# Second cross-attention in whole batches: mixing with the values as weights, transposed outputs, and each batch's keys made one batch ahead

## The chip, the cores and the metric

The kernel runs on one core of a Trainium2 chip. A core has the matrix engine (TensorE: PE for its matmuls, PEld for its weight loads), the vector engine (VectorE, DVE), the scalar engine (ScalarE, ACT), GpSimd (POOL) and SyncE (SP) for DMAs. Each engine works through its own instructions in order and waits on semaphores for the others. The metric is device time in microseconds for one execution of the whole program, less is better.

## The reference, cut to what matters

The program is a chain of residual layers on `x` (128 batches of 32 rows of 128 values), with a context of 257 rows per batch: a cross-attention, a self-attention, a mixture of experts, a second cross-attention, another self-attention, a second mixture of experts. The change touches the second cross-attention only:

```python
q_a = rope(heads(lin(x, W_qa, b_qa)));  q_t = rope(heads(lin(x, W_qt, b_qt)))
k_a = rope(heads(lin(ctx, W_ka, b_ka))); k_t = rope(heads(lin(ctx, W_kt, b_kt)))
v_a, v_t = heads(lin(ctx, W_va, b_va)), heads(lin(ctx, W_vt, b_vt))
s_a = einsum('bhtd,bhkd->bhtk', q_a, k_a)
s_t = einsum('bhtd,bhkd->bhtk', q_t, k_t) * sigmoid(gating_factor)
w = softmax(concatenate([s_a, s_t], -1) / sqrt(16), axis=-1)
out = einsum('bhtk,bhkd->bhtd', w, concatenate([v_a, v_t], 2))
x = lin(out, W_o, b_o) + x
```

There are 8 heads of 16 values, and both context inputs are the same 257 rows.

## The kernel before, in words

The function is `cross_attention_two` (from L1480). A tile is 128 rows of `x`, that is 4 batches of 32 rows; there are 32 tiles. The 8 heads stand in two groups of four (`p` = 0 and 1). A unit `u` is one batch and one head group, so a tile has 8 units: `b, p = divmod(u, 2)`. In a unit the rows of a score matrix are 4 heads x 32 queries = 128, the columns 257 keys of kind a and 257 of kind t.

The matrix engine works by small functions. `scores` (L1586) multiplies the widened queries `wide` by the keys `ka` or `kt`, in the two 64-row halves of the array. `turn` (L1601) transposes the probabilities `prob` four times into the bank `ps_t`. `mix` (L1615) multiplies one unit's transposed probabilities, as the weights (`pT`, 128 x 128), by 64 columns of the values `v`, four products into `ps_o`. `keys_a`, `keys_t` (L1646, L1652) each make the keys and their rotated partners of one batch, six products of split fp32r operands, into the banks `ps_x` and `ps_y`. `values` (L1658) makes the values of a batch, six products, into `ps_x`. So `ps_x` is used in turn by keys a, keys t and values, and each must be taken out before the next is made. Once a tile come `turn_x` and `own_q` (the tile's own normed rows and queries), `last_values` (the 257th context row), `turn_last` and `mix_last` (its part of the mixing), `gather` (L1681: selects each head's own columns) and `project` (L1688).

The vector engine takes results out: `rotate` (L2022, two operations per key kind), `maximum` (L2014) for the softmax, `keep_values` (L2032), `keep_last_values` (L2094, tensor `vlb`), `rotate_own` (L2076, four operations on the queries), and `output` (L2101). It also prepares `x` of the tile after next: `weigh` (L2040, tensor `weighed`, 128 x 1024) multiplies eight gathered rows by their shares, `sum_rows` (L2048, `summed`) adds them up, `add_rows` (L2055) adds them to `x`. ScalarE exponentiates (`exp`, L1801) and copies `ps_t` to `pT`. GpSimd finishes the rotations (`add_keys`), widens the queries of kind t, spreads the last values, splits the context and issues the row gathers.

The order of the work is written out by hand in the function `tile` of each engine (matrix engine L1704, ScalarE L1854, GpSimd L1979, vector engine L2164), and the waits are named signals. On the vector engine `weigh` stands behind unit 4, `sum_rows` behind unit 5, `keep_last_values` behind unit 3, and `rotate_own` ahead of the copy of the values in unit 5.

Of the kernel before, what the change touches and what calls it, by code (L numbers as in the profile page):

```python
# [16 lines left out]
P = 128  # L17
B, N, D = 128, 32, 128
M = 257
# [1460 lines left out]
def cross_attention_two(nc, sh, d):  # L1480
# [18 lines left out]
    def col(k):  # L1499
# [3 lines left out]
                f"scored:{UN} maxed:{UN} exped:{UN} kept:{UN} turned:{UN} pT:{UN} mixed:{UN} "  # L1503
                "stats mean log rstd normed z_kept xT_turned xT q_made q_parts qa qt wide_a wide_t last_made "
                "vl_biased vl pl_turned plT mixed_all inv maskinv masked o_made oT projected with_bias done "
# [4 lines left out]
    with ExitStack() as ctx:  # L1510
# [25 lines left out]
        inv, maskinv, om, oT, y = sb("inv", BT, G), sb("maskinv", BT, G, HG), sb("om", BT, H, HD), sb("oT", P), sb("y", D)  # L1536
# [7 lines left out]
        block = ctx.enter_context(nc.Block())  # L1544

# [39 lines left out]
        def _(pe):  # L1585
# [29 lines left out]
            def mix(t, s, u):  # L1615
                b, p = divmod(u, 2)
                pe.wait_ge(S["pT"].sem, S["pT"].upto(t, u + 1))
                pe.wait_ge(S["v"].sem, S["v"].upto(t, b + 1))
                if u == 0:
# [17 lines left out]
            def mix_last(t, s):  # L1637
                pe.wait_ge(S["vl"].sem, S["vl"].upto(t))
                pe.wait_ge(S["plT"].sem, S["plT"].upto(t))
                for p in range(G):  # L1640
                    at = slice(p * GW, (p + 1) * GW)
                    mm = pe.matmul(ps_o[:, :, at], plT[:, p, :], vl[:, s, :, at], start=False, stop=True,
                                   skip_group_check=True)
                mm.then_inc(S["mixed_all"].sem, 1)
# [36 lines left out]
            def gather(t):  # L1681

                pe.wait_ge(S["masked"].sem, S["masked"].upto(t))
                for b in range(BT):
                    mm = pe.matmul(ps_y[:, b * N:(b + 1) * N], om[:, b, :, :], pick, start=True, stop=True)
                mm.then_inc(S["o_made"].sem, 1)

            def project(t):  # L1688
                pe.wait_ge(S["oT"].sem, S["oT"].upto(t))
                pe.matmul(ps_y[:, 0:P], oT[:, :], w("y_o"), start=True, stop=True)\  # L1690
# [13 lines left out]
            def tile(t, s, prev=True, nxt=True):  # L1704
                n = 1 - s
                scores(t, s, 0)
                scores(t, s, 1)
                pe.wait_ge(S["v"].sem, S["v"].upto(t, 1))
                if prev:
                    if S["with_bias"].given(t - 2):  # L1710
                        pe.wait_ge(S["with_bias"].sem, S["with_bias"].upto(t - 2))
                keys_a(t, s, 1)
                if prev:
                    mix(t - 1, n, UN - 2)
                    turn(t - 1, n, UN - 1)
                keys_t(t, s, 1)

                if prev:
                    mix(t - 1, n, UN - 1)
                    turn_last(t - 1, n)  # L1720
                values(t, s, 1)
                if nxt:
                    turn_x(t + 1)

                scores(t, s, 2)
                scores(t, s, 3)
                turn(t, s, 0)
                pe.wait_ge(S["v"].sem, S["v"].upto(t, 2))
                if nxt:
                    pe.wait_ge(S["xT"].sem, S["xT"].upto(t + 1))  # L1730
                keys_a(t, s, 2)
                if prev:
                    mix_last(t - 1, n)
                turn(t, s, 1)
                keys_t(t, s, 2)
                mix(t, s, 0)

                mix(t, s, 1)
                values(t, s, 2)
                if prev:  # L1740
                    gather(t - 1)
                turn(t, s, 2)
                if nxt:
                    if not isinstance(t, int) or t > 0:
                        pe.wait_ge(S["oT"].sem, S["oT"].upto(t - 1))
                    ctx_wait(pe, t + 1, n)
                    last_values(t + 1, n)

                scores(t, s, 4)
                scores(t, s, 5)  # L1750
                pe.wait_ge(S["v"].sem, S["v"].upto(t, 3))
                if prev:
                    pe.wait_ge(S["oT"].sem, S["oT"].upto(t - 1))
                if nxt:
                    pe.wait_ge(S["vl_biased"].sem, S["vl_biased"].upto(t + 1))
                keys_a(t, s, 3)
                mix(t, s, 2)
                turn(t, s, 3)
                keys_t(t, s, 3)

                mix(t, s, 3)
                pe.wait_ge(S["kt_parts"].sem, S["kt_parts"].upto(t, 4))
                if nxt:
                    own_q(t + 1)
                values(t, s, 3)
                turn(t, s, 4)

                scores(t, s, 6)
                scores(t, s, 7)
                pe.wait_ge(S["v"].sem, S["v"].upto(t, 4))  # L1770
                if nxt:
                    pe.wait_ge(S["q_parts"].sem, S["q_parts"].upto(t + 1))
                    keys_a(t + 1, n, 0)
                mix(t, s, 4)
                turn(t, s, 5)
                if nxt:
                    keys_t(t + 1, n, 0)

                mix(t, s, 5)
                if nxt:  # L1780
                    values(t + 1, n, 0)
                turn(t, s, 6)
                if prev:
                    project(t - 1)

            def finish():
                t, s = TILES - 1, 1
                mix(t, s, UN - 2)
                turn(t, s, UN - 1)
                mix(t, s, UN - 1)  # L1790
                turn_last(t, s)
                mix_last(t, s)
                pe.wait_ge(S["with_bias"].sem, S["with_bias"].upto(t - 1))
                gather(t)
# [5 lines left out]
        def _(act):  # L1800
# [14 lines left out]
            def keep_pT(t, s, u):  # L1815
                act.wait_ge(S["turned"].sem, S["turned"].upto(t, u + 1))
                if S["mixed"].given(t, u - 1):
                    act.wait_ge(S["mixed"].sem, S["mixed"].upto(t, u - 1))
# [16 lines left out]
            def keep_oT(t):  # L1835
                act.wait_ge(S["o_made"].sem, S["o_made"].upto(t))
                act.activation(oT[:, :], ps_y[:, 0:P], ACT.Copy).then_inc(S["oT"].sem, 1)
# [8 lines left out]
            def start():  # L1846
# [5 lines left out]
                keep_xT(0)  # L1852

            def tile(t, s, prev=True, nxt=True):  # L1854
                n = 1 - s
                exp(t, s, 0)
                if prev:
                    keep_pT(t - 1, n, UN - 1)
                if nxt:
                    norm_x(t + 1)  # L1860
                exp(t, s, 1)
                if prev:
                    keep_last(t - 1)
                if nxt:
                    keep_xT(t + 1)
                    round_ctx(t + 1, n, 0)
                keep_pT(t, s, 0)
                for u in range(2, UN):
                    exp(t, s, u)
# [1183 lines left out]
```

## Time and profile before

| what | value |
|---|---|
| median of 3 runs | 3265.24 us (3263.58 to 3268.47) |
| the profiled execution | 3269.46 us, its span 3267.7 us |
| PE busy in the span | 2659.8 us (81%) |
| PEld busy | 2173.0 us (67%) |
| DVE busy | 2150.7 us (66%) |
| ACT, POOL busy | 1595.0 us (49%), 1628.3 us (50%) |
| mixing products of this stage (L1625) | 2048 passes, 262.2 us |
| granted PE clock over the span | 0.92 |

### The profile page before, as it was taken

The numbers are of one execution on the slowest core, as the hardware profiler recorded it, in microseconds if no ns is written. First come the engines' busy times: TensorE is split into PE (matmuls) and PEld (weight loads), VectorE is DVE, ScalarE is ACT, GpSimd is POOL, SyncE is SP. The second block draws the span as 40 slices with busy tenths as digits, with TensorE's granted clock in tenths as the row PEclk, the third lists the DMA queues.
The fourth block names the chain that finished last, engine by engine and source line by source line (L and its number), as shares of the span: only waits on it lengthen the run. The fifth ranks groups of instructions, "written<-read, shape, count | busy, mean of one in ns | idle before, by whom it ended". The sixth has DMA issues, their size and how long they took to land. (4 is left out here: it accounts for less than half of the span.)

```text
span 3267.7 us, 85764 instructions
## 1 busy us (share of the span) xinstructions
PE 2659.8 (81%) x28352; PEld 2173.0 (67%) x28352; DVE 2150.7 (66%) x5966; ACT 1595.0 (49%) x4701; POOL 1628.3 (50%) x2714
## 2 busy tenths in 40 slices
PE   7999999996766139977999999999996776677596
PEld 4666666665555039976888888888885665565474
DVE  5777777775898426655677776777765555676444
ACT  5666666665565013332444444444444555666243
POOL 3555555553677730017777777777752221222442
PEclk9999999999888569988999999999998898888798
DMA  2000000000111536641111111111100002000124
GB/s 94 27 19 26 19 26 19 26 20 2 41 51 49 201 106 177 173 141 34 32 35 30 36 36 30 36 36 30 36 20 1 2 0 85 15 15 19 44 60 112
DMA packets 156941, 160.16 MB, mean 49 GB/s; under 512 B 22704, under 2 KB 135728, under 8 KB 155952
## 3 DMA queue, kind: packets, MB, share of 16 engines
q1 hardware_dynamic: 85376, 79.95, 8.6%
q0 software_dynamic: 20736, 42.64, 4.4%
q10 hardware_dynamic: 50608, 34.75, 3.4%
q8 instruction: 123, 2.02, 0.3%
q14 instruction: 98, 0.80, 0.1%
HBM read 103.56 MB, written 53.69 MB: 48 GB/s over the span
## 5 line engine op out<-in xcount | busy, mean ns | idle before, releaser
L1944 POOL DMA_INDIRECT y_picked<-f_ys,idy x256 | 246.2, 962 | 309.4 <-POOLq L98 267.0
L1811 ACT ACTIVATE y_prob<-y_ps_s,y_mx 128x514 f32<-128x514 f32 x256 | 176.5, 689 | 410.2 <-DVE y_mx L2019 410.2
L2332 POOL DMA_INDIRECT f_xs<-acc,f_idx x256 | 265.3, 1036 | 130.5 <-issue 80.7
L1096 ACT ACTIVATE x_prob<-x_ps_s,x_mx 128x289 f32<-128x289 f32 x512 | 253.0, 502 | 98.0 <-DVE x_mx L1339 97.4
L1625 PE MATMUL y_ps_o<-y_v,y_pT 128*128 128x64 f32 x2048 | 262.2, 273 | 10.9 <-DVE y_om L2112 9.0
L1625 PEld LDWEIGHTS y_ps_o<-y_v,y_pT 128*128 128x128 f32 x2048 | 246.9, 191 | 29.2 <-ACT y_pT L1819 28.8
L1339 DVE TENSOR_REDUCE x_mx<-x_ps_s 128x2 f32<-128x578 f32 x256 | 192.9, 754 | 56.8 <-PE x_ps_s L899 56.7
L1819 ACT ACTIVATE y_pT<-y_ps_t 128x512 f32<-128x512 f32 x256 | 152.9, 597 | 149.2 <-PE y_ps_t L1611 146.1
L1894 POOL TENSOR_TENSOR y_ka<-y_ka,y_ka_sin 128x257 f32<-128x257 f32 x128 | 139.1, 1087 | 141.3 <-DVE y_ka_sin L2029 138.2
L1346 DVE COPY x_pT<-x_ps_t 128x512 f32<-128x512 f32 x256 | 175.3, 685 | 46.6 <-PE x_ps_t L913 46.5
L2019 DVE TENSOR_REDUCE y_mx<-y_ps_s 128x1 f32<-128x514 f32 x256 | 176.0, 688 | 27.3 <-PE y_ps_s L1597 25.4
L913 PE MATMUL x_ps_t<-consts,x_prob 128*128 128x128 f32 x1024 | 164.3, 283 | 1.1 <-DVE x_pT L1346 1.1
L83 POOL TENSOR_TENSOR x_px<-x_prob,consts 128x64 f32<-128x64 f32 x256 | 75.0, 293 | 174.5 <-ACT x_prob L1096 172.7
L1611 PE MATMUL y_ps_t<-consts,y_prob 128*128 128x128 f32 x1024 | 159.6, 279 | 0.0
L913 PEld LDWEIGHTS x_ps_t<-consts,x_prob 128*128 128x128 f32 x1024 | 115.1, 144 | 60.8 <-issue 55.7
L2037 DVE TENSOR_TENSOR y_v<-y_ps_x,rows 128x512 f32<-128x512 f32 x128 | 88.3, 690 | 81.5 <-PE y_ps_x L106 81.5
L2535 PE MATMUL fe_ps_x<-consts,fe_xg 128*128 128x128 f32 x320 | 62.5, 276 | 93.0 <-DMA fe_xg<-f_xs 93.0
L1611 PEld LDWEIGHTS y_ps_t<-consts,y_prob 128*128 128x128 f32 x1024 | 119.3, 149 | 21.3 <-issue 13.3
L2544 PE MATMUL fe_ps_u<-f_weights,fe_xT 128*128 x640 | 132.1, 330 | 0.0
L1113 ACT ACTIVATE x_klog<-x_ps_y,eps 128x257 f32<-128x257 f32 x128 | 61.0, 477 | 138.1 <-PE x_ps_y L964 138.1
L2587 ACT ACTIVATE fe_act<-fe_ps_u 128x192 f32<-128x192 f32 x160 | 53.0, 331 | 154.6 <-PE fe_ps_u L2544 154.6
L2622 DVE COPY fe_xT<-fe_ps_x 128x256 f32<-128x256 f32 x160 | 66.5, 415 | 81.6 <-PE fe_ps_x L2535 81.4
(496 smaller groups left out, 8449.2 us busy)
## 6 DMA issues: line engine op xcount, KB each, us to landing
fe_xg<-f_xs SPq DMA_DIRECT2D x320, 64.0 KB, 2.2
f_ys<-fe_yk ACTq DMA_DIRECT2D x160, 128.0 KB, 2.4
x_ctxT<-ctx_dram SPq DMA_DIRECT2D x32, 514.0 KB, 3.6
y_ctxT<-ctx_dram SPq DMA_DIRECT2D x32, 514.0 KB, 3.6
f_weights<-w_one_dram ACTq DMA_DIRECT2D x1, 10240.0 KB, 29.6
ge_xg<-g_xs SPq DMA_DIRECT2D x72, 66.0 KB, 1.9
f_xs<-acc,f_idx POOLq DMA_INDIRECT x256
y_picked<-f_ys,idy POOLq DMA_INDIRECT x256
```

The source lines that it names most:

```text
L913: mm = pe.transpose(ps_t[:, (g * MC + c) * P:(g * MC + c + 1) * P], prob[:, p, g, c * P:(c + 1) * P], ident)
L1096: ins = act.activation(prob[:, p, g, :], ps_s[:, gg, 0:KEYS], ACT.Exp, bias=mx[:, p, g:g + 1], accum_out=den[:, s, b, gg:gg + 1])
L1339: dve.tensor_reduce(mx[:, p, :], ps_s[:, 2 * p:2 * p + 2, 0:KEYS], AX.X, ALU.max, negate=True)\
L1346: dve.tensor_copy(pT[:, u % 2, :, :, :], ps_t[:, :].rearrange("p (g c n) -> p g c n", g=2, c=MC))\
L1611: mm = pe.transpose(ps_t[:, (g * MC + c) * P:(g * MC + c + 1) * P], prob[:, p, g, c * P:(c + 1) * P], ident)
L1625: mm = pe.matmul(ps_o[:, b, at:at + GW], pT[:, u % 2, g, c, :], v[:, b % 2, c, g * D + at:g * D + at + GW], start=(u == 0 and g == 0 and c ...
L1811: ins = act.activation(prob[:, p, :, :], ps_s[:, 2 * p:2 * p + 2, 0:M], ACT.Exp, bias=mx[:, p:p + 1], accum_out=den[:, s, b, p:p + 1])
L1819: act.activation(pT[:, u % 2, :, :, :], ps_t[:, :].rearrange("p (g c n) -> p g c n", g=2, c=MC), ACT.Copy).then_inc(S["pT"].sem, 1)
L1894: pool.tensor_tensor(dst[:, j % 2, :], dst[:, j % 2, :], part[:, :], ALU.add).then_inc(S[name].sem, 1)
L1944: pool.indirect_dma_start(out=picked[:, t % 2, k * D:(k + 1) * D], out_offset=None, in_=ys, in_offset=bass.IndirectOffsetOnAxis(ap=idy[:, ...
L2019: dve.tensor_reduce(mx[:, p:p + 1], ps_s[:, 2 * p:2 * p + 2, 0:M], AX.XY, ALU.max, negate=True)\
L2332: pool.indirect_dma_start(out=self.xs, out_offset=bass.IndirectOffsetOnAxis(ap=self.idx[:, t, k:k + 1], axis=0), in_=row, in_offset=None). ...
```

## The change

A loop over the four whole batches replaces the written-out units on every engine. In mixing, the values become the weights (64 columns) and the transposed probabilities the moving side (128 queries); the two head groups write to the upper and the lower 64 partitions of `ps_o`, so the output comes out transposed. A batch's mixing needs both of its units. The division by the softmax sum follows the transposed layout: ScalarE spreads the masked reciprocals (`spread`), the matrix engine transposes them into spare columns of the score banks (`gather`), ScalarE copies them (`shares`), the vector engine multiplies (`own_heads`) and adds the heads up in two steps (`sum_heads`). The keys of the next batch are made before the scores of the present one. ScalarE takes over `widen_t` and `spread_last_values` from GpSimd.

```diff
-            def mix(t, s, u):
-                b, p = divmod(u, 2)
-                pe.wait_ge(S["pT"].sem, S["pT"].upto(t, u + 1))
+            def mix(t, s, b):
+                pe.wait_ge(S["pT"].sem, S["pT"].upto(t, 2 * b + 2))
...
                 for g in range(2):
-                    at = p * GW
                     for c in range(MC):
-                        mm = pe.matmul(ps_o[:, b, at:at + GW], pT[:, u % 2, g, c, :],
-                                       v[:, b % 2, c, g * D + at:g * D + at + GW],
-                                       start=(u == 0 and g == 0 and c == 0), stop=False, skip_group_check=True)
+                        for p in range(G):
+                            mine = slice(p * GW, (p + 1) * GW)
+                            mm = pe.matmul(ps_o[mine, b, :], v[:, b % 2, c, g * D + p * GW:g * D + (p + 1) * GW],
+                                           pT[:, p, g, c, :], start=(b == 0 and g == 0 and c == 0), stop=False,
+                                           skip_group_check=True)
...
             def mix_last(t, s):
...
+                for b in range(BT):
+                    for p in range(G):
+                        mine = slice(p * GW, (p + 1) * GW)
+                        mm = pe.matmul(ps_o[mine, b, :], vl[:, s, b, mine], plT[:, p, :], start=False, stop=True,
+                                       skip_group_check=True)
...
             def gather(t):
...
-                    mm = pe.matmul(ps_y[:, b * N:(b + 1) * N], om[:, b, :, :], pick, start=True, stop=True)
+                    mm = pe.matmul(ps_s[:, b, SPARE:SPARE + P], om[:, b, :, :], ident, start=True, stop=True)
...
+                for b in range(BT):
+                    one = ahead(t, s, b, nxt)
+                    if one:
+                        pe.wait_ge(S["v"].sem, S["v"].upto(t, b + 1))
...
+                        if b == 2 and nxt:
+                            pe.wait_ge(S["vl_biased"].sem, S["vl_biased"].upto(t + 1))
+                        if b == 3:
+                            pe.wait_ge(S["q_parts"].sem, S["q_parts"].upto(t + 1))
+                        keys_a(*one)
...
+                    scores(t, s, 2 * b)
+                    scores(t, s, 2 * b + 1)
+                    if b:
+                        turn(t, s, 2 * b - 1)
...
+                    if one:
+                        keys_t(*one)
+                    if b:
+                        mix(t, s, b - 1)
...
+                    if b == 2 and nxt:
+                        pe.wait_ge(S["kt_parts"].sem, S["kt_parts"].upto(t, 4))
+                        own_q(t + 1)
+                    if one:
+                        values(*one)
+                    if b == 0 and prev:
+                        pe.wait_ge(S["exped"].sem, S["exped"].upto(t, 2))
+                        gather(t - 1)
+                        mix_last(t - 1, n)
+                    if b == 1 and nxt:
...
+                        last_values(t + 1, n)
+                    if b == 3 and prev:
+                        project(t - 1)
+                    turn(t, s, 2 * b)
...
+            def spread(t):
...
+                act.activation(om[:, :, :, :].rearrange("p b h d -> p (b h) d"),
+                               bc(maskinv[:, :, :, :].rearrange("p b g h -> p (b g h)").unsqueeze(2), (P, BT * H, HD)),
+                               ACT.Copy).then_inc(S["spread"].sem, 1)
...
+            def own_heads(t):
...
+                dve.tensor_tensor(own[:, :, :, :].rearrange("p b h n -> p b (h n)"), ps_o[:, :, :], shares[:, :, :],
+                                  ALU.mult).then_inc(S["masked"].sem, 1)
...
+                    if b == 2 and nxt:
+                        keep_last_values(t + 1, n)
+                    if one:
+                        rotate("ka", 0, ka, ka_sin, one[0], one[2])
+                    maximum(t, s, 2 * b)
+                    maximum(t, s, 2 * b + 1)
+                    if one:
+                        rotate("kt", 1, kt, kt_sin, one[0], one[2])
...
+                    if b == 1 and prev:
+                        sum_heads(t - 1)
+                    if b == 2 and more and nxt:
+                        add_rows(t + 2)
+                    if one:
+                        keep_values(one[0], s, one[2])
...
+                    if b == 0 and prev:
+                        own_heads(t - 1)
+                    if b == 1 and more and nxt:
+                        weigh(t + 2, s)
+                        sum_rows(t + 2)
+                    if b == 2 and nxt:
+                        rotate_own(t + 1)
+                    if b == 3 and nxt:
+                        widen_a(t + 1, n)
+                    if b == 3 and prev:
+                        with_bias(t - 1)
```

How the order moves on the vector engine, in the middle of a tile. `y_v` is the copy of a batch's values, `y_weighed` and `y_summed` the product and the sum of the gathered rows, `y_vlb` the last values with their bias, `y_ka` and `y_ka_sin` the first rotation of the next keys. Before, from the copy of the values of batch 2:

```order
L2037 TENSOR_TENSOR y_v<-y_ps_x,rows 128x512
L2098 TENSOR_TENSOR y_vlb<-y_ps_y,y_bias_l 8x128
L2019 TENSOR_REDUCE y_mx<-y_ps_s 128x1
L2028 SCALAR_TENSOR_TENSOR y_ka<-y_ps_x,cols,y_rope 128x257
L2029 SCALAR_TENSOR_TENSOR y_ka_sin<-y_ps_y,cols,y_rope 128x257
L2045 TENSOR_TENSOR y_weighed<-y_picked,w 128x1024
L2028 SCALAR_TENSOR_TENSOR y_kt<-y_ps_x,cols,y_rope 128x257
```

And after the change, from the sums of the heads in batch 1 to the first rotation of batch 2:

```order
L2114 TENSOR_TENSOR y_half<-y_own 128x256
L2119 TENSOR_TENSOR y_oT<-y_half 128x128
L2032 TENSOR_TENSOR y_v<-y_ps_x,rows 128x512
L2040 TENSOR_TENSOR y_weighed<-y_picked,w 128x1024
L2047 TENSOR_REDUCE y_summed<-y_weighed 128x128
L2093 TENSOR_TENSOR y_vlb<-y_ps_y,y_bias_l 8x128
L2023 SCALAR_TENSOR_TENSOR y_ka<-y_ps_x,cols,y_rope 128x257
```

The product and the sum of the rows now stand next to each other, behind the values and ahead of the last values' bias, which stood directly behind the values before.

On the matrix engine, at the same place: L1687 and L1688 are the two products of `last_values` (L1677 and L1678 before), L1620 is `turn` (L1611 before), L104 to L106 are the products of a key group, L1606 is `scores` (L1597 before), L1625 is `mix` before. Before:

```order
L1677 MATMUL y_ps_y<-W,y_last 8x128
L1678 MATMUL y_ps_y<-W,y_last 8x128
L1597 MATMUL y_ps_s<-y_ka,y_wide 128x257 x2
L1597 MATMUL y_ps_s<-y_kt,y_wide 128x257 x2
L104 MATMUL y_ps_x<-y_ctx_hi,y_w_hi 128x258
L105 MATMUL y_ps_x<-y_ctx_lo,y_w_hi 128x258
L106 MATMUL y_ps_x<-y_ctx_hi,y_w_lo 128x258
L104 MATMUL y_ps_y<-y_ctx_hi,y_w_hi 128x258
L105 MATMUL y_ps_y<-y_ctx_lo,y_w_hi 128x258
L106 MATMUL y_ps_y<-y_ctx_hi,y_w_lo 128x258
L1625 MATMUL y_ps_o<-y_v,y_pT 128x64 x4
```

After:

```order
L1687 MATMUL y_ps_y<-W,y_last 8x128
L1688 MATMUL y_ps_y<-W,y_last 8x128
L1620 MATMUL y_ps_t<-consts,y_prob 128x128 x4
L104 MATMUL y_ps_x<-y_ctx_hi,y_w_hi 128x258
L105 MATMUL y_ps_x<-y_ctx_lo,y_w_hi 128x258
L106 MATMUL y_ps_x<-y_ctx_hi,y_w_lo 128x258
L104 MATMUL y_ps_y<-y_ctx_hi,y_w_hi 128x258
L105 MATMUL y_ps_y<-y_ctx_lo,y_w_hi 128x258
L106 MATMUL y_ps_y<-y_ctx_hi,y_w_lo 128x258
L1606 MATMUL y_ps_s<-y_ka,y_wide 128x257 x2
L1606 MATMUL y_ps_s<-y_kt,y_wide 128x257 x2
```

The scores stood between the last values and the next key group; now the key group comes first, behind a turning alone, and the scores come behind it.

## Rows read from the trace of the kernel before

**Rows 1.** Windows: us, busy time (instructions) of each engine, granted clock, DMA share, GB/s.
```profile
1577.00:1980.00 403.00, 384.56 (x2962) 329.42 (x2960) 286.98 (x595) 169.76 (x429) 296.92 (x453) 1.00 0.13 34
```
**Rows 2.** Timeline of PE: start us, us, engine, line, op, out<-in; last mixing, tiles 0 and 30.
```profile
1532.41 1.13 PE L1642 MATMUL y_ps_o<-y_vl,y_plT 8*128 8x256 f32 x4
...
2466.14 1.13 PE L1642 MATMUL y_ps_o<-y_vl,y_plT 8*128 8x256 f32 x4
```
**Rows 3.** Timeline of PE, one batch in the middle of the stage.
```profile
2008.48 0.39 PE L104 MATMUL y_ps_x<-y_ctx_hi,y_w_hi 128*128 128x258 f32 x1
...
2009.32 1.00 PE L1625 MATMUL y_ps_o<-y_v,y_pT 128*128 128x64 f32 x8
2010.15 0.61 PE L1611 MATMUL y_ps_t<-consts,y_prob 128*128 128x128 f32 x4
...
2012.45 1.16 PE L1672 MATMUL y_ps_y<-y_xT,W 128*128 128x128 f32 x8
2013.37 0.36 PE L104 MATMUL y_ps_x<-y_w_hi,y_ctx_hi 128*128 128x256 f32 x1
...
2014.17 0.60 PE L1611 MATMUL y_ps_t<-consts,y_prob 128*128 128x128 f32 x4
...
2015.77 0.39 PE L104 MATMUL y_ps_x<-y_ctx_hi,y_w_hi 128*128 128x258 f32 x1
```
**Rows 4.** Timeline of DVE in the same batch; [idle before <- what ended it].
```profile
2007.58 0.28 DVE L2098 TENSOR_TENSOR y_vlb<-y_ps_y,y_bias_l 8x128 f32<-8x128 f32 x1 [1.32 <-PE y_ps_y L1678]
...
2009.52 0.48 DVE L2028 SCALAR_TENSOR_TENSOR y_ka<-y_ps_x,cols,y_rope 128x257 f32<-128x257 f32 x1 [0.66 <-PE y_ps_y L106]
...
2010.31 1.22 DVE L2045 TENSOR_TENSOR y_weighed<-y_picked,w 128x1024 f32<-128x1024 f32 x1
...
2013.65 0.35 DVE L2085 SCALAR_TENSOR_TENSOR y_q<-y_ps_y,cols,y_rope 128x128 f32<-128x128 f32 x1 [0.65 <-PE y_ps_y L1672]
...
2014.69 0.68 DVE L2037 TENSOR_TENSOR y_v<-y_ps_x,rows 128x512 f32<-128x512 f32 x1
2015.29 1.96 DVE L2052 TENSOR_REDUCE y_summed<-y_weighed 128x128 f32<-128x1024 f32 x1
2017.16 0.68 DVE L2019 TENSOR_REDUCE y_mx<-y_ps_s 128x1 f32<-128x514 f32 x1
```
**Rows 5.** Timeline of PE in the first cross-attention, around mixing in 32-column tiles.
```profile
402.88 0.70 PE L954 MATMUL x_ps_x<-x_ctxT,W 128*128 128x257 f32 x2 [0.17 <-ACT x_xT L1127]
403.51 0.64 PE L926 MATMUL x_ps_o<-x_pT,x_v 128*32 128x128 f32 x16
403.98 1.06 PE L942 MATMUL x_ps_o<-x_pxT,x_vx 128*32 128x128 f32 x32
404.96 0.66 PE L913 MATMUL x_ps_t<-consts,x_prob 128*128 128x128 f32 x4
```
**Rows 6.** Timeline of PE: four gaps, each by the first work behind it.
```profile
1493.62 0.58 PE L104 MATMUL y_ps_x<-y_ctx_hi,y_w_hi 128*128 128x258 f32 x1 [2.66 <-DVE y_ka_sin L2029]
835.36 1.97 PE L310 MATMUL a_ps<-consts,a_prob 128*128 128x128 f32 x8 [3.10 <-ACT a_prob L443]
2872.41 1.97 PE L310 MATMUL m_ps<-consts,m_prob 128*128 128x128 f32 x8 [2.71 <-ACT m_prob L443]
2569.59 1.18 PE L310 MATMUL b_ps<-consts,b_prob 128*128 128x128 f32 x8 [1.89 <-ACT b_prob L443]
```
**Rows 7.** Windows behind these gaps (the fourth is the step before 2569.59).
```profile
1493.62:1505.62 12.00, 10.11 (x46) 7.88 (x46) 4.65 (x12) 4.04 (x11) 8.26 (x15) 0.58 0.13 33
835.36:842.36 7.00, 7.00 (x137) 6.27 (x137) 6.33 (x17) 2.44 (x7) 5.47 (x6) 0.56 0.14 41
2872.41:2879.41 7.00, 6.36 (x138) 5.46 (x138) 3.68 (x23) 3.35 (x11) 1.88 (x2) 0.76 0.07 22
2556.70:2563.70 7.00, 6.58 (x140) 5.64 (x141) 1.77 (x8) 2.41 (x7) 0.00 (x0) 0.76 0.01 2
2569.59:2576.59 7.00, 6.24 (x148) 5.23 (x149) 2.79 (x11) 2.87 (x9) 0.63 (x2) 1.00 0.01 2
```

More of the change, by code:

```diff
@@ L1544, in cross_attention_two, with ahead @@
         block = ctx.enter_context(nc.Block())
+        SPARE = M + 3
+        def ahead(t, s, b, nxt):
+            if b + 1 < BT:
+                return t, s, b + 1
+            return (t + 1, 1 - s, 0) if nxt else None
         def run(eng, tile, start, finish):
@@ L1705, in tile @@
                 n = 1 - s
[L1706 to L1781, printed above, removed]
@@ L1852, in start @@
                 keep_xT(0)
+                widen_t(0, 0)
+                spread_last_values(0, 0)
             def tile(t, s, prev=True, nxt=True):
                 n = 1 - s
[L1856 to L1869, printed above, removed]
[L1870 to L1874 removed]
+                for b in range(BT):
+                    if b == 0 and prev:
+                        spread(t - 1)
+                    if b:
+                        keep_pT(t, s, 2 * b - 1)
+                    elif prev:
+                        keep_pT(t - 1, n, UN - 1)
+                    exp(t, s, 2 * b)
+                    exp(t, s, 2 * b + 1)
+                    if b == 0 and prev:
+                        keep_last(t - 1)
+                    if b == 0 and nxt:
+                        norm_x(t + 1)
+                    if b == 1 and nxt:
+                        keep_xT(t + 1)
+                    if b == 2 and nxt:
+                        spread_last_values(t + 1, n)
+                    if b == 3 and nxt:
+                        widen_t(t + 1, n)
+                    if nxt:
+                        round_ctx(t + 1, n, b)
+                    if b == 0 and prev:
+                        keep_shares(t - 1)
+                    keep_pT(t, s, 2 * b)
             def finish():
                 t = TILES - 1
+                spread(t)
                 keep_pT(t, 1, UN - 1)
                 keep_last(t)
[L1880 removed]
+                keep_shares(t)
             run(act, tile, start, finish)
@@ new lines, in tile @@
+                for b in range(BT):
+                    one = ahead(t, s, b, nxt)
+                    if b == 0 and prev:
+                        invert(t - 1, n)
+                    if b == 2 and nxt:
+                        keep_last_values(t + 1, n)
[3 more added lines that the diff above has]
+                    maximum(t, s, 2 * b + 1)
+                    if one:
+                        rotate("kt", 1, kt, kt_sin, one[0], one[2])
+                    if b == 0 and nxt:
+                        moments(t + 1)
+                    if b == 1 and prev:
+                        sum_heads(t - 1)
+                    if b == 2 and more and nxt:
+                        add_rows(t + 2)
+                    if one:
+                        keep_values(one[0], s, one[2])
+                    if b == 0 and nxt:
+                        norm_x(t + 1)
+                    if b == 0 and prev:
+                        own_heads(t - 1)
+                    if b == 1 and more and nxt:
+                        weigh(t + 2, s)
+                        sum_rows(t + 2)
+                    if b == 2 and nxt:
+                        rotate_own(t + 1)
+                    if b == 3 and nxt:
@@ L2194, in tile @@
                         widen_a(t + 1, n)
-                    if u == 6 and more and nxt:
-                        add_rows(t + 2)
-                    if u == 7 and prev:
+                    if b == 3 and prev:
                         with_bias(t - 1)
```

180 lines of the change are left out of this document (81 added, 99 removed).

## The prediction

> **What bounds the kernel now.** I read the page first: the matrix engine (PE) is busy most of the span, and the change touches one stage, the second cross-attention. Then the windows of that stage: in 403 us PE is busy 384.56, the vector engine (DVE) 286.98, at a granted clock of 1.00 (2.4 GHz) [rows 1]. So PE sets the pace, and the other engines matter where PE waits for them. Then the timeline, for the period of a tile: the last mixing of tile 0 starts at 1532.41, that of tile 30 at 2466.14 [rows 2], so a tile takes 933.73 / 30 = 31.1 us.
>
> Next, PE's own work, by the distance from one group's start to the next [rows 3]. Six key products take 0.84 us (2008.48 to 2009.32). One mixing of half a batch, 8 passes of 64 columns (each fp32 product is two passes), takes 0.83 (to 2010.15), 0.104 a pass. Own queries, 8 passes of 128 columns: 0.92 (0.115 each). Values: 0.80. Four turnings and two score units, with the switch of the array to half height and back: 1.60 (2014.17 to 2015.77). A turning alone I take as four passes at 0.104, 0.42. A batch today is two key groups 1.68, scores and a turning 1.60, the other turning 0.42, two mixings 1.66, values 0.80: 6.16, and four batches 24.6. Once a tile come own queries 0.92, gather 0.92, last values 0.46, the last mixing about 1.1, projection and the small turnings 0.6: 4.0. That is 28.6 of work and 2.5 of waits in 31.1.
>
> **The change, part by part.** *Mixing.* The weights become 64 columns of values, the moving side 128 queries, the two head groups stand in two column halves of the array. The nearest row is the first cross-attention, which mixes in quarters of 32 columns: 16 and then 32 passes of 128 columns start at 403.51, and the next full-width group at 404.96 [rows 5]. Four at a time they are 12 rounds, at 0.107 (between the 0.104 and 0.115 above) 1.28, and 0.17 is left for leaving the tiles. Entering costs 0.20: the two passes of 257 columns before them start at 402.88 and need about 2 x 0.215, to 403.31. With halves instead of quarters a batch is 16 passes, two at a time, 8 x 0.107 = 0.86, plus 0.37 = 1.23 against 1.66: 0.43 less. The price lies between 0.86 (switch hidden) and, were the halves not to overlap, 16 x 0.107 + 0.37 = 2.08; I take 1.23, since [rows 5] show both the overlap and the switch.
>
> A rule speaks against that overlap. In [rows 5] 48 loads and 48 passes fit in 1.45 us, so loads run under other tiles' passes. The Trainium skill (TensorE: Matmul & The Clock Gate, Part 3, What overlaps and what doesn't) says that a weight load overlaps running matmuls only when its row group differs, which the two column halves do not. By that rule the 16 loads of each mixing would stand between the passes; the row disagrees, and the sum goes by the row.
>
> *Work per batch and tile now.* 1.68 + 1.60 + 0.42 + 1.23 + 0.80 = 5.73, four times 22.9. Gather, projection, own queries and last values keep their passes; the last mixing becomes 16 short passes in column halves, 0.86 + 0.37 instead of about 1.1. So 4.1, together 27.0: 1.6 less than now. Hiding a rotation of the keys (DVE, 0.79 a pair [rows 4]) is not new: scores and a turning stand in for the mixing and turning that hid it.
>
> *Moved between engines.* ScalarE (ACT) gets four small copies for the wide queries, four for the last values, the spread and the shares; GpSimd loses two products. ACT waits for DVE or PE between most of its steps now, and none of its new copies stands on the path below except by some tenths; I price them at nothing; were one of the 128x512 copies on the path, it would add about 0.6. On GpSimd (POOL) the eight row gathers of a tile stay eight and only change places. Its sum of the queries now waits for the end of batch 2, and behind it stand a row gather, a context split and the next tile's first key sum; that sum is due 1.9 us after the same moment, so nobody waits longer. DVE gets two small sums, some 0.65 a tile; its 287 of 403 us have room, but not at every place.
>
> *The new order on DVE is what costs.* Keys now come ahead of the scores, so PE may not start the next key group before the values it made last are out of the bank. DVE begins 1.04 us after the first product of a group (2008.48 to 2009.52) [rows 3, 4]; the copy takes 0.68, and 0.60 until DVE goes on. Measured from the start of the values PE is free after 0.80 plus what follows, DVE after 1.04 + 0.68 + 0.05. In batch 1 turning and last values (0.88) nearly cover that: 0.1 wait. In batch 3 projection and turning (0.65): 0.3. In batch 0 gather and last mixing cover it, and the reciprocals before the first rotation cost nothing more.
>
> Batch 2 is different. The sums of the gathered rows were spread over two units, each behind a rotation; now product (1.22) and sum (1.87 until the next) stand together behind the values made in batch 1, and the last values' bias (0.28) behind them [rows 4]. PE's next key group waits for that bias. From the start of those values: 1.04 + 0.60 + 1.22 + 1.87 + 0.28, and 0.05 for each of two handovers, 5.1 us; PE has 0.80 + 0.46 + 0.42 = 1.7 of work. **PE stands idle 3.4 us**, and DVE's rotations, maxima and all the rest follow later by as much. At the end of batch 2 the own queries' rotation (1.04 [rows 4]) stands behind the values, not ahead of them, and PE's first key group of the next tile waits for it: 1.04 + 0.60 + 1.04 + 0.1 = 2.8 against 0.80 + 0.42, **1.55 us idle**. Waits are then 3.4 + 1.55 + 0.3 + 0.1 = 5.35, and a tile 27.0 + 5.35 = 32.35 at full clock: 1.25 more than now.
>
> *The clock.* PE's clock has fallen after such gaps. At the start of this very stage, where the code has the same pair on DVE ahead of a rotation, PE waited 2.66 us, and the next 12 us ran at 0.58. After 3.10 us in the first self-attention the next 7 us ran at 0.56, after 2.71 in the last one at 0.76; after 1.89 in the second one 7 us ran at 0.76 in one step and at 1.00 in the next [rows 6, 7]. Work lost is (1 - clock) x time: 3.1 and 1.7 us for the long gaps in 7 us, 1.7 or nothing for the short. For the 3.4 us gap I take 2.2, nearer the lower, because part of the low stretch falls into the wait; for the 1.55 one 0.6, a third of 1.7. Behind the gap PE's work stands on the path (keys, scores, turning, keys follow each other with no wait), so this is paid in full: 2.8, bounds 0 and 4.8.
>
> *Sum.* 30 tiles (0 to 29) have the pair of sums: 30 x (1.25 + 2.8) = 121.5. The last two, without them, gain 31.1 - 28.95, about 2 each: -4. Start and end of the stage differ by too little to price. So +117: the profiled execution's 3269.46 us (span 3267.7) becomes 3387; the median of the runs is 4.2 lower than that execution, 3265.24, and so I forecast 3382.
>
> **Rivals.** *A: the clock holds.* PE works 384.56 of 403 us in this stage [rows 1], which speaks for it; the 2.66 us gap in this stage [rows 6, 7] speaks against. Then 30 x 1.25 - 4 = +33: 3299.
> *B: the column halves load and multiply in turn.* The mechanism is that of the skill's rule above. Sixteen loads of 64 columns at half of 0.104 add 0.83 to each mixing and to the last one, 4.2 a tile, 125 us: 3507. [rows 5] speak against it: in turn, 48 loads of a quarter and 12 rounds would need 2.5 us, not 1.45.
> *C: faster.* Entering and leaving column tiles costs nothing, because the loads for the next shape go ahead in the meantime; the place is the four mixings and the last one, the price 5 x 0.37 = 1.85 a tile. A tile is then 30.5 at full clock, 0.6 under today's, and the kernel is faster as soon as the low clock costs less than 0.6 a tile; at none it is 30 x -0.6 - 4 = -22: 3243. For it: full-width groups follow each other without a gap [rows 3]. Against: [rows 5], where the groups on both sides of the tiles start late, and the gaps of [rows 6].
> *D: nothing seen*, between A and C: 3265.
>
> **How the numbers follow.** The forecast holds at 0.70: its own range is from a mixing without switches (-55) to the full price of both gaps (+60), 3327 to 3442. A 0.12, B 0.06, C 0.08, D 0.04. Forecast, A and B are slower by over 0.2% (6.5 us, about what a measurement here tells from no change): 0.88. C is the 0.08 faster, D the 0.04 within. The range leaves out C, D, most of B and a little of A: 3292 to 3445.
>
> **What would show it.** In the changed profile: keys released by DVE's last-values bias, about 30 times 3.4 us of PE idle; by the rotation of the own queries, some 31 times 1.5; the granted clock of the stage well under 1.00; eight mixing products in about 0.9, with 0.4 of gaps around them; a tile of about 35 us. A tile under 31 with the gaps in place would say that PE's groups are cheaper than priced. No idle PE behind the values made in batch 1 would break the forecast at its root. A clock of 1.00 would make it A.

## The result and the profile after

The changed kernel takes 3349.93 us (median of 4 runs, 3348.09 to 3359.39) against 3265.92 for the kernel before on the same chip (4 runs): a ratio of 1.0263, 95% interval 1.0242 to 1.0284. It is **slower by 2.6%**, 84 us. The profiled execution took 3359.39 us (span 3357.6), 90 more than that of before; its granted clock over the whole span is 0.903.

First the windows of the stage (us, busy time and instructions of PE, PEld, DVE, ACT and POOL, granted clock, DMA share, GB/s), kernel after:

```profile
1577.00:1980.00 403.00, 332.81 (x2819) 270.86 (x2819) 271.50 (x566) 188.65 (x495) 236.34 (x389) 0.95 0.12 31
1980.00:2383.00 403.00, 334.07 (x2822) 270.87 (x2822) 272.40 (x560) 186.06 (x486) 233.98 (x383) 0.94 0.11 31
```

Against [rows 1] PE has lost 52 of its 385 busy us in 403, at a clock that is no longer 1.00, and DVE is busy for less too. So no engine took PE's place as the one that is always busy; PE waits. The waits of PE in the same 806 us, some 24 tiles (us in total, times, longest), say for what:

```profile
PE y_ps_x L104 <- DVE y_vlb L2093: 73.8, 24, 3.1
PE y_ps_x L104 <- DVE y_q_sin L2080: 37.5, 24, 1.6
PE y_ps_x L104 <- DVE y_y L2125: 26.4, 23, 1.2
```

Each row is one wait a tile, always PE's first key product (L104): 3.07 us for the last values' bias, 1.56 for the rotation of the own queries, 1.15 for the output's bias. PE's timeline gives the period of a tile, by the last mixing of tiles 0 and 30:

```profile
1534.56 1.09 PE L1652 MATMUL y_ps_o<-y_plT,y_vl 8*64 8x128 f32 x16
...
2560.86 1.09 PE L1652 MATMUL y_ps_o<-y_plT,y_vl 8*64 8x128 f32 x16
```

Tile 30 starts its last mixing 94.7 us later than in [rows 2]; the execution as a whole ends 90 us later. From tile 2 (1602.42) to tile 28 (2495.70) a tile takes 34.36 us, against 31.1 before. One tile, from 1569.71 to 1602.42, kept the full clock (1.00) and took 32.71. So the 3.2 us that a tile has lost are 1.6 at full clock and 1.65 of low clock.

The longest wait, on PE (start us, us, engine, line, op, out<-in, and in brackets the idle time before and what ended it):

```profile
2020.70 0.36 PE L104 MATMUL y_ps_x<-y_w_hi,y_ctx_hi 128*128 128x256 f32 x1
...
2022.11 0.66 PE L1620 MATMUL y_ps_t<-consts,y_prob 128*128 128x128 f32 x4
2025.84 0.38 PE L104 MATMUL y_ps_x<-y_ctx_hi,y_w_hi 128*128 128x258 f32 x1 [3.07 <-DVE y_vlb L2093]
...
2027.07 1.23 PE L1606 MATMUL y_ps_s<-y_ka,y_wide 64*128 64x257 f32 x4
2028.09 1.07 PE L1606 MATMUL y_ps_s<-y_kt,y_wide 64*128 64x257 f32 x4
2029.08 0.94 PE L1620 MATMUL y_ps_t<-consts,y_prob 128*128 128x128 f32 x4
2029.78 0.37 PE L104 MATMUL y_ps_x<-y_ctx_hi,y_w_hi 128*128 128x258 f32 x1
```

and on DVE in the meantime:

```profile
2021.69 0.69 DVE L2032 TENSOR_TENSOR y_v<-y_ps_x,rows 128x512 f32<-128x512 f32 x1
2022.29 1.22 DVE L2040 TENSOR_TENSOR y_weighed<-y_picked,w 128x1024 f32<-128x1024 f32 x1
2023.55 1.88 DVE L2047 TENSOR_REDUCE y_summed<-y_weighed 128x128 f32<-128x1024 f32 x1
2025.34 0.26 DVE L2093 TENSOR_TENSOR y_vlb<-y_ps_y,y_bias_l 8x128 f32<-8x128 f32 x1
```

Product and sum of the gathered rows stand between the copy of the values and the small bias that PE waits for. Behind the wait a score unit takes 1.02 us from start to start, where 0.54 is usual: PE works at the lower of its two levels, 1.2 GHz, until about 2029.8 (granted clock 0.50 from 2026.30 to 2029.70). From keys to keys it takes 3.94 us there; the same group of work takes 2.37 in batch 1 (2016.24 to 2018.61). How long the low stretch lasts differs from tile to tile. Three tiles by the release of each of the two longer waits:

```profile
1580.77 0.38 PE L104 MATMUL y_ps_x<-y_ctx_hi,y_w_hi 128*128 128x258 f32 x1 [3.07 <-DVE y_vlb L2093]
1588.98 0.39 PE L104 MATMUL y_ps_x<-y_ctx_hi,y_w_hi 128*128 128x258 f32 x1 [1.56 <-DVE y_q_sin L2080]
...
1613.45 0.58 PE L104 MATMUL y_ps_x<-y_ctx_hi,y_w_hi 128*128 128x258 f32 x1 [3.07 <-DVE y_vlb L2093]
1623.14 0.38 PE L104 MATMUL y_ps_x<-y_ctx_hi,y_w_hi 128*128 128x258 f32 x1 [1.56 <-DVE y_q_sin L2080]
...
1716.00 0.58 PE L104 MATMUL y_ps_x<-y_ctx_hi,y_w_hi 128*128 128x258 f32 x1 [3.08 <-DVE y_vlb L2093]
1727.09 0.38 PE L104 MATMUL y_ps_x<-y_ctx_hi,y_w_hi 128*128 128x258 f32 x1 [1.56 <-DVE y_q_sin L2080]
```

The same work takes 8.21, 9.69 and 11.09 us. Of the 28 tiles with this wait that I measured so, one is like the first (the clock held), 25 like the second (9.63 to 9.81), two like the third. Windows behind the first and the third show the clock, 1.00 and 0.66:

```profile
1580.77:1588.90 8.13, 6.65 (x58) 5.56 (x58) 4.88 (x12) 3.99 (x11) 2.85 (x6) 1.00 0.15 24
...
1716.00:1725.50 9.50, 9.50 (x58) 7.82 (x58) 3.72 (x8) 3.40 (x10) 2.77 (x5) 0.66 0.03 7
```

The mixing itself, PE after:

```profile
2004.68 1.09 PE L1634 MATMUL y_ps_o<-y_pT,y_v 128*64 128x128 f32 x16
2005.70 0.39 PE L104 MATMUL y_ps_x<-y_w_hi,y_ctx_hi 128*128 128x256 f32 x1
```

Sixteen passes and the way out of the halves take 1.02 us from start to start; it begins 0.13 late behind the keys. That is 1.15 a batch. The 0.13 is not a price of the halves: the loads of a mixing wait there for ScalarE's copy of the turned probabilities (`y_pT`), and in the kernel before a mixing of full width that waits for this copy begins just as late (2011.45, behind a key product of 2011.20 that takes 0.12). From the waits after (us in total, times, longest) and the timeline before:

```profile
PEld y_ps_o L1634 <- ACT y_pT L1797: 12.5, 71, 0.2
```
```profile
2011.45 0.97 PEld L1625 LDWEIGHTS y_ps_o<-y_v,y_pT 128*128 128x128 f32 x8 [0.17 <-ACT y_pT L1819]
```

### The profile page after: what moved, and what is told of

The parts are those of the page before. It is cut to its first block and busy times, and to the rows that moved or that the text cites. A ratio compares the mean times of both kernels' runs of the same rounds, so it can differ in the third digit from the quotient of the medians.

```text
span 3357.6 us, 86845 instructions
## 1 busy us (share of the span) xinstructions
PE 2614.3 (78%) x28736; PEld 2094.9 (62%) x28736; DVE 2181.5 (65%) x6030; ACT 1687.1 (50%) x4989; POOL 1535.4 (46%) x2650
## 5 line engine op out<-in xcount | busy, mean ns | idle before, releaser
L104 PE MATMUL y_ps_x<-y_ctx_hi,y_w_hi 128*128 128x258 f32 x256 | 102.1, 399 | 178.4 <-DVE y_vlb L2093 87.1
L1907 POOL TENSOR_TENSOR y_ka<-y_ka,y_ka_sin 128x257 f32<-128x257 f32 x128 | 94.2, 736 | 250.2 <-DVE y_ka_sin L2024 250.1
L104 PEld LDWEIGHTS y_ps_x<-y_ctx_hi,y_w_hi 128*128 128x128 f32 x256 | 52.8, 206 | 202.2 <-issue 194.5
L1620 PE MATMUL y_ps_t<-consts,y_prob 128*128 128x128 f32 x1024 | 174.5, 296 | 0.8 <-ACT y_pT L1797 0.8
L2014 DVE TENSOR_REDUCE y_mx<-y_ps_s 128x1 f32<-128x514 f32 x256 | 167.0, 685 | 9.3 <-PE y_ps_s L1606 9.0
L1620 PEld LDWEIGHTS y_ps_t<-consts,y_prob 128*128 128x128 f32 x1024 | 117.4, 147 | 64.0 <-issue 64.0
L2023 DVE SCALAR_TENSOR_TENSOR y_ka<-y_ps_x,cols,y_rope 128x257 f32<-128x257 f32 x128 | 62.2, 486 | 139.2 <-PE y_ps_y L106 139.2
L1634 PE MATMUL y_ps_o<-y_pT,y_v 128*64 128x128 f32 x2048 | 141.7, 281 | 3.1 <-ACT y_pT L1797 1.4
```

Source lines behind the costliest of these rows:

```text
L104: pe.matmul(out, left_hi, right_hi, start=True, stop=False)
L1620: mm = pe.transpose(ps_t[:, (g * MC + c) * P:(g * MC + c + 1) * P], prob[:, p, g, c * P:(c + 1) * P], ident)
L1634: mm = pe.matmul(ps_o[mine, b, :], v[:, b % 2, c, g * D + p * GW:g * D + (p + 1) * GW], pT[:, p, g, c, :], start=(b == 0 and g == 0 and c ...
L2014: dve.tensor_reduce(mx[:, p:p + 1], ps_s[:, 2 * p:2 * p + 2, 0:M], AX.XY, ALU.max, negate=True)\
```

## The experiments

My theory after the result: the mixing is a gain, and the loss is the order of the work on DVE. Three instructions that PE's keys wait for stand behind others that could as well come earlier or later, and the longest of these waits also lowers PE's clock. The rivals: DVE as a whole bounds the new order; the clock falls for another reason; the column halves bring nothing. Each experiment starts from the changed kernel; ratios are to the kernel before, and a difference of 0.01 in the ratio is 33 us.

**1. The bias ahead of the sums.** DVE, `tile`:

```diff
-                    if b == 2 and nxt:
-                        keep_last_values(t + 1, n)
...
+                    if b == 1 and nxt:
+                        keep_last_values(t + 1, n)
                     if b == 1 and more and nxt:
                         weigh(t + 2, s)
                         sum_rows(t + 2)
```

> The last values' bias goes ahead of the product and the sum of the gathered rows on DVE, nothing else moves. In the changed kernel a tile takes 34.36 us: 26.87 of PE work, waits of 3.07 (bias), 1.56 (own queries) and 1.20 (output bias), and 1.65 of low clock. Theory (PE's wait is for one instruction queued behind 3.1 us of DVE work): PE's first keys of batch 2 start at once, but DVE's rotation of them still stands behind the sum, so PE stops at the second keys instead, for about 1.3 us; that is short enough for the clock to hold. Tile about 31.0, kernel 3350 - 30 x 3.3 = 3250 us. Rival 1 (only the name of the wait changes, DVE is late by as much): the tile drops by the bias alone, 0.3, the clock still falls, 3341 us. Rival 2 (wait shortened, clock falls after 1.3 us too): 3300 us.

Measured: 3263.08 us, ratio 0.998 (0.9965 to 0.9994); a tile of 31.47 us (27 tiles from 1595.24). One instruction in another place takes back the whole loss, though not the further 13 us that I had expected. The waits of PE, same stretch:

```profile
PE y_ps_x L104 <- DVE y_q_sin L2080: 40.7, 26, 1.6
PE y_ps_x L104 <- DVE y_ka_sin L2024: 32.3, 25, 1.6
PE y_ps_x L104 <- DVE y_y L2125: 30.8, 26, 2.1
```

The bias is gone from the list, and in its place the second keys wait 1.3 us for DVE's rotation of the first, as the theory said. The clock of the stage is 0.99: two of the 27 tiles took 33.18 and 35.52 us, and in both it was 0.50 for a while behind the wait for the own queries; the others average 31.24, near the 31.0 expected. The first rival needed 3341, the second 3300.

**2. The sums where PE has other work.**

```diff
+                    if b == 0 and more and nxt:
+                        weigh(t + 2, s)
                     if one:
                         keep_values(one[0], s, one[2])
                     if b == 0 and nxt:
                         norm_x(t + 1)
+                    if b == 0 and more and nxt:
+                        sum_rows(t + 2)
...
-                    if b == 1 and more and nxt:
-                        weigh(t + 2, s)
-                        sum_rows(t + 2)
```

> Product and sum of the gathered rows go from the end of batch 1 to batch 0 of the same tile, where gather and last mixing follow the values on PE: the product ahead of the copy of the values, the sum behind the normalized queries. Theory (it is the place, not the amount, of DVE's work that costs): the 3.07 us wait for the bias goes to 0.1 or less, in its place at most 0.3 to 0.5 of waits in batches 0 and 1, and the granted clock of the stage goes from 0.95 to 0.99 or more. Tile 26.87 + 1.56 + 1.20 + 0.4 = 30.0, kernel 3350 - 30 x 4.3 = 3220 us, faster than before by 1.4%. Rival (DVE bounds this order wherever the sums stand): waits of 2 us or more turn up in batch 0, clock still below 0.98, 3310 us or more.

Measured: 3228.24 us, ratio 0.9868 (0.9843 to 0.9893); a tile of 30.10 (27 tiles from 1590.65). Windows and waits of PE:

```profile
1577.00:2383.00 806.00, 728.98 (x6459) 592.46 (x6461) 607.59 (x1285) 430.11 (x1123) 558.97 (x882) 1.00 0.13 35
```
```profile
PE y_ps_x L104 <- DVE y_q_sin L2080: 42.6, 27, 1.6
PE y_ps_x L104 <- DVE y_y L2125: 31.3, 27, 1.5
PE y_ps_x L104 <- DVE y_ka_sin L2024: 0.3, 1, 0.3
```

DVE does exactly the same work, and no long wait turns up elsewhere: it is the place. DVE does not bound this order. With waits of some 1.57 and 1.16 us left in every tile, the clock of the stretch is 1.00. That is rounded: in two of the 27 tiles (31.70 and 31.46 us, where the median is 30.04) the granted clock fell behind the wait for the own queries, to 0.50 from 1938.37 to 1940.37 in the first of them. In the other 25 these two waits cost nothing but themselves.

**3. The same wait with PE busy in it.** PE, ahead of the wait for the bias:

```diff
                         if b == 2 and nxt:
+                            for k in range(28):
+                                pe.transpose(ps_s[:, 0, 0:P], ident, ident)
                             pe.wait_ge(S["vl_biased"].sem, S["vl_biased"].upto(t + 1))
```

> 28 turnings of the identity on PE, into a bank of scores that is free, ahead of the wait for the last values' bias: at 0.104 us each they take 2.9 of the 3.07 us, so the wait is as long as before but PE is busy in it. Nothing else changes. Theory (the fall of the clock is a second cost of the wait, paid in full): the clock of the stage goes to 0.99 or more, the tile from 34.36 to 32.7, the kernel to 3350 - 30 x 1.65 = 3300 us. Rival 1 (the low clock hides in the later waits for DVE, which then grow): 3345 us. Rival 2 (the clock falls for another reason, such as the half-height scores or the column halves): clock 0.95 and 3350 us.

Measured: 3313.56 us, ratio 1.0135 (1.0112 to 1.0158). Windows, and PE at one such place:

```profile
1577.00:2383.00 806.00, 736.54 (x6616) 615.49 (x6614) 568.93 (x1186) 395.22 (x1034) 495.83 (x814) 1.00 0.12 32
```
```profile
2025.22 0.66 PE L1620 MATMUL y_ps_t<-consts,y_prob 128*128 128x128 f32 x4
2025.71 3.22 PE L1726 MATMUL y_ps_s<-consts 128*128 128x128 f32 x28
2028.93 0.38 PE L104 MATMUL y_ps_x<-y_ctx_hi,y_w_hi 128*128 128x258 f32 x1
```

From the turning to the keys 3.71 us pass, as before (2022.11 to 2025.84: 3.73), but the clock holds (in one of the 27 tiles it fell, behind the wait for the own queries), and a tile takes 32.80 (27 tiles from 1592.35), where the one tile of the changed kernel that kept its clock took 32.71. So it is PE's idleness in the wait that lowers the clock, and not the half-height scores or the column halves, which run here as before. The low clock is some 42 us of the kernel (1.0263 less 1.0135, give or take 10 us by the two intervals), half of the whole loss.

**4. The old mixing in the new order.** Probabilities as weights again:

```diff
-                for g in range(2):
-                    for c in range(MC):
-                        for p in range(G):
-                            mine = slice(p * GW, (p + 1) * GW)
-                            mm = pe.matmul(ps_o[mine, b, :], v[:, b % 2, c, g * D + p * GW:g * D + (p + 1) * GW],
-                                           pT[:, p, g, c, :], start=(b == 0 and g == 0 and c == 0), stop=False,
-                                           skip_group_check=True)
+                for p in range(G):
+                    at = p * GW
+                    for g in range(2):
+                        for c in range(MC):
+                            mm = pe.matmul(ps_o[:, b, at:at + GW], pT[:, p, g, c, :],
+                                           v[:, b % 2, c, g * D + at:g * D + at + GW],
+                                           start=(b == 0 and p == 0 and g == 0 and c == 0), stop=False, skip_group_check=True)
```

> The four mixings of a tile go back to probabilities as weights and 64 columns of values as the moving side, eight products of two passes; the last mixing, the gather and the order of all work stay as changed. The mixed values then land in the bank with queries down and columns across, and the later steps read them as if turned, so the output is not the reference's. Theory (the new mixing is a gain by itself, 1.15 us a batch against 1.66, and PE's time there is on the path): tile + 4 x 0.5 = +2.0, kernel 3350 + 60 = 3410 us. Rival (mixing only covers DVE's rotation of the second keys, so its length does not matter): 3350 us, with waits for the rotation smaller.

Measured: 3447.09 us, ratio 1.0542 (1.0513 to 1.0571); a tile of 37.26 (24 tiles from 1610.10). The mixing is on the path, and worth more than I gave it: 91 us by the ratios, not 60. Its row:

```profile
2446.17 2.00 PE L1634 MATMUL y_ps_o<-y_v,y_pT 128*128 128x64 f32 x16
2448.01 1.11 PE L1682 MATMUL y_ps_y<-y_xT,W 128*128 128x128 f32 x8
```

From start to start it is 1.84, against 1.02 for the new one. Four times 0.82 is 3.3 us, somewhat more than the 2.9 by which the mean tile grew (the median tile grew by 3.1).

**5. The two halves apart.**

```diff
-                for g in range(2):
-                    for c in range(MC):
-                        for p in range(G):
+                for p in range(G):
+                    for g in range(2):
+                        for c in range(MC):
```

> The same sixteen passes of each of the four mixings, with the loop over the two column halves outermost: eight passes of one half and then eight of the other, instead of one and one. Theory (a pass of one half runs at the same time as its neighbour of the other half, which the alternating order makes possible): a mixing goes from 1.02 us to between 1.66 and 1.84 (16 x 0.104, 16 x 0.115), four times 0.64 to 0.82 a tile, kernel 3350 + 77 to 98, about 3437 us. Rival (the passes go one after another in either order and are only short because their weights are half as many columns): a mixing stays at 1.02 and the kernel at 3350 us.

Measured: 3439.93 us, ratio 1.0532 (1.0508 to 1.0556), by the same passes in another order. One of its mixings:

```profile
2005.48 1.58 PE L1634 MATMUL y_ps_o<-y_pT,y_v 128*64 128x128 f32 x16
2007.00 0.39 PE L104 MATMUL y_ps_x<-y_w_hi,y_ctx_hi 128*128 128x256 f32 x1
```

It takes 1.52 instead of 1.02, so the rival falls. The single passes in the two traces bear out the theory. In the changed kernel two passes start within 0.01 us of each other, and the next two 0.109 later. In experiment 5 the starts fall into two series, which I read as the two halves, each with 0.109 between its passes (0.16 behind the first): one from 2005.49 to 2006.30, the other from 2005.98 to 2006.79. So passes of the same half follow one another, and the second half begins while the first still runs; this is why a mixing takes less than the 1.66 to 1.84 expected. The size of the kernel's time came out right for a partly wrong reason. Four times 0.5 is 2.0 us a tile, where I had 2.6 to 3.3; the rest of the 3.1 by which the tile grew is in longer waits (3.3 for the bias, 1.55 for the output's bias) and a clock of 0.93. In that trace product and spread on DVE take 1.45 and 1.08 us (medians) instead of 1.22 and 0.68; why stays open.

**6 and 7. The other two waits.** From experiment 2 on: the own queries ahead of the copy of the values, and then the spread of the wide queries too.

```diff
+                    if b == 2 and nxt:
+                        rotate_own(t + 1)
+                    if b == 3 and nxt:
+                        widen_a(t + 1, n)
                     if one:
                         keep_values(one[0], s, one[2])
...
-                    if b == 2 and nxt:
-                        rotate_own(t + 1)
-                    if b == 3 and nxt:
-                        widen_a(t + 1, n)
```

> The sums in batch 0 as in the run before (a tile of 30.1 us at full clock, 3228 us), and the rotation of the own queries ahead of the copy of the values in batch 2. Theory (the 1.56 us wait is again only for an instruction queued behind the copy): DVE has 1.8 us idle there and the own queries are made 0.8 us before the values, so 1.04 of rotation goes into that idle time and the copy starts some 0.2 us late; the wait for the own queries falls from 1.56 to about 0.5, tile 29.1, kernel 3228 - 30 = 3198 us. Rival (the own queries then delay the copy, and PE waits for the copy as long as before): tile 30, 3228 us.

> As the run above, and the spread of the wide queries (0.68 us on DVE) goes ahead of the copy of the values in batch 3, so that behind the copy only the output's bias stands. Theory: the 1.20 us wait for the bias falls to about 0.5, since DVE has 1.2 us idle ahead of that copy; tile 28.4, kernel 3198 - 22 = 3176 us, 2.8% faster than before; clock of the stage 1.00. Rival (the sum of the queries on GpSimd comes too late for the spread, so the copy is held back by it): the wait stays at 1.2, 3198 us or more.

Measured: 3192.94 us, ratio 0.9787 (0.9767 to 0.9807), with the queries alone; 3177.63 us, **ratio 0.9736 (0.9717 to 0.9755)**, with both. Tiles take 29.13 and 28.52 us. The waits of PE with both:

```profile
PE y_ps_x L104 <- DVE y_v L2032: 21.6, 30, 0.8
PE y_ps_x L104 <- DVE y_y L2125: 14.6, 27, 0.6
PE y_ps_x L104 <- DVE y_ka_sin L2024: 0.3, 1, 0.3
```

Where PE waited 5.8 us a tile, 1.3 are left. This version beats both kernels: four blocks of DVE's list in other places turn 2.6% slower into 2.6% faster.

## Why the prediction was right

The forecast was 3382 us and the result 3350, inside the range of 3292 to 3445 and on the forecast's side. Its steps, counted as there (from one start to the next; the trace's idle time is some 0.2 us shorter, since it begins at the end of the last record):

| per tile, us | forecast | measured |
|---|---|---|
| PE's work | 27.0 | 26.3 |
| wait for the last values' bias | 3.4 | 3.3 |
| wait for the own queries | 1.55 | 1.74 |
| wait in batch 3 (ends with batch 0's keys) | 0.3 | 1.4 |
| wait in batch 1 | 0.1 | none of its own |
| tile at full clock | 32.35 | 32.71 |
| low clock | 2.8 | 1.65 |
| tile | 35.15 | 34.36 |

- **The long wait** was right in place, cause and size. From the start of the values to the release I had 5.1 us; it is 5.14 (2020.70 to 2025.84). The two sums are the 1.22 and 1.88 of the rows above, as in [rows 4], and experiments 1 and 2 show that they are the cause.
- **The own queries** too, 0.2 longer than forecast.
- **The wait in batch 3 was mis-sized.** The step "in batch 3 projection and turning (0.65): 0.3" counted the copy of the values alone. Ahead of the bias that PE waits for stands the spread of the wide queries as well:

```profile
2006.81 0.69 DVE L2032 TENSOR_TENSOR y_v<-y_ps_x,rows 128x512 f32<-128x512 f32 x1 [1.18 <-PE y_ps_x L106]
2007.42 0.68 DVE L1900 TENSOR_TENSOR y_wide<-y_q,y_mask 128x512 f32<-128x512 f32 x1
2008.02 0.28 DVE L2125 TENSOR_TENSOR y_y<-y_ps_y,rows 128x128 f32<-128x128 f32 x1
```

 Moving the spread ahead of the copy (experiment 6 to 7) gave 0.6 a tile.
- **The wait in batch 1** was counted twice: the copy of those values is already part of the long wait, which lies at the same place.
- **PE's work** was 0.7 too dear: a mixing is 1.15, not 1.23, the last mixing 1.02, not 1.23 either, and scores with a turning and the keys 2.37, not 2.44. (The measured 26.3 is what the waits leave of the tile of 32.71.) That the waits came out 1.1 longer and the work 0.7 shorter than forecast, so that the sum is only 0.36 off, is luck. The new copies on ScalarE were priced at nothing, and no row of PE's waits names them.
- **What the mixing saves** was too low: 0.43 a batch, from the 0.83 of one half in [rows 3]. The other half there, with its way in, takes 1.00 (2011.45 to 2012.45), and experiment 4 has 0.82 between the two forms. For the same reason the split of the old tile into 28.6 of work and 2.5 of waits is off: in [rows 1] PE is idle for 18.4 of 403 us, 1.4 a tile. The sum did not rest on either, since the old tile was measured and the new one built up from its own groups.
- **The low clock** was the largest miss, 1.65 for 2.8. The mechanism is shown by experiment 3. For the long wait I took 2.2, where 1.5 is usual (9.7 less 8.21 us); for the 1.55 one 0.6, where experiment 2 has a fall in two of 27 tiles, each some 1.5 us longer than the others: 0.1 a tile. Over 30 tiles the low clock alone makes 34 us too many, and the tile at full clock 11 too few. That is 24 of the 32 us by which the forecast was high; another 5 are that the profiled execution lay 9.5 us above the median this time, where 4.2 was taken off.
- **Rival A** (the clock holds) was run as experiment 3: 1.0135, 3309 us (1.0135 x 3265) against its 3299. **Rival B** (halves load and multiply in turn) falls by the 1.02 us of a mixing: 16 weight loads of 0.137 us each (median) would alone take 2.2 in turn, and 1.1 two at a time. The Trainium skill (TensorE: Matmul & The Clock Gate, Part 3, What overlaps and what doesn't) lets a load overlap running matmuls only in another row group; here all loads have the same 128 rows, and the trace disagrees. **Rival C** (the switch is free, faster) was half right: by 1.02 less 8 x 0.107 the switch shows as about 0.16 a mixing, where the forecast had 0.37 (some of the way in may hide in the wait for the copy). But it needed a low clock of under 0.6 a tile. **Rival D** (nothing seen) falls by the 84 us.

## What to carry to other kernels

When PE's next product waits for a bank, count what stands on the other engine's list between the copy that empties the bank and the last instruction that PE waits for; everything there that nobody needs soon belongs behind it, or to a place where PE has other work. Here a gain on PE of 91 us was only kept once the list of the engine that feeds it was laid out again for the new order. Price a long wait of PE twice, once as time and once as the low clock behind it, and see from rows how often shorter waits in the same kernel have that second price at all.

## What the runs showed that I had not expected

- Behind 28 waits of nearly the same length (3.07 to 3.08 us, one 3.22) the clock held once, fell for about 1.5 us' worth of work 25 times and for 2.9 twice: the cost comes in steps, not in proportion to the wait. Behind the shorter wait for the own queries (1.59 and 1.60 us where it fell) the clock fell in two of 27 tiles in experiments 1 and 2 and in one in experiment 3, while in experiments 6 and 7, with 0.8 us of waiting left there, all 27 tiles measured have 1.00.
- Sixteen fp32 passes with 64 columns of weights and 128 moving take 1.02 us in alternating halves and 1.52 one half after the other; sixteen with 128 columns of weights and 64 moving take 1.84. The order of two loops decides a third of a mixing.
- Turnings that do nothing, put into a wait of PE, made the changed kernel faster by 42 us (ratio 1.0135 against 1.0263).
